# Another order of projections, turns and copies in the per-head loop of a gated delta-rule attention stage

## The edit

The bank of the second chunk's key-key product changes from b10 to b01. On TensorE, the turn of o (half 1) goes from before V half 0 to behind inner_x, V half 1 from before outer_w to behind it, G half 0 from before corner to behind the product u of chunk 0, and the key-key product of chunk 1 from there to behind the product o of chunk 0. ScalarE's list changes accordingly: silu V moves behind the copies of level 3, shape_o half 1 behind silu K, and the take of G half 0 behind the copy of u. On VectorE, gate_o moves behind first(0), and first(1) behind the computation of r.

```diff
@@ -1977,9 +1977,6 @@
             order[f"p{half}"] += [("k", p), ("q", p)] if more else []
             order[f"p{half}"] += [("o", h - 1)] if h >= 1 else []
             order[f"p{half}"] += [("v", p), ("g", p)] if more else []
-        if more:
-            order["b11"] += [("kk", p)]
-            order["b10"] += [("kk", p)]
         if h >= 0:
             order["b01"] += [("u", h)]
             order["b02"] += [("state", h)]
@@ -1987,7 +1984,8 @@
             order["b10"] += [("ks", h)]
             order["b12"] += [("qs", h)]
         if more:
-            order["b01"] += [("mT", p)]
+            order["b11"] += [("kk", p)]
+            order["b01"] += [("kk", p), ("mT", p)]
             order["b02"] += [("mT", p)]
         if h >= 0:
             order["b11"] += [("u", h)]
@@ -2016,7 +2014,7 @@
     S = range(SY)
     PAD = TAPS - 1
     Q, K, V, G = range(4)
-    KK_BANK, MT_BANK, U_BANK = ("b11", "b10"), ("b02", "b01"), ("b01", "b11")
+    KK_BANK, MT_BANK, U_BANK = ("b11", "b01"), ("b02", "b01"), ("b01", "b11")
     DONE_BEFORE = -1e30
     nth = l2_fill_counts()
     with Stage(nc, "l2_heads") as st:
@@ -2337,18 +2335,16 @@
                     project(p, Q, "q", 1)
                 inner_w(0, h)
                 inner_w(1, h)
-                if h >= 1:
-                    turn_o(h - 1, 1)
                 if more:
                     project(p, V, "v", 0)
                 inner_x(0, h)
                 inner_x(1, h)
-                if more:
-                    project(p, V, "v", 1)
+                if h >= 1:
+                    turn_o(h - 1, 1)
                 outer_w(0, h)
                 outer_w(1, h)
                 if more:
-                    project(p, G, "g", 0)
+                    project(p, V, "v", 1)
                 corner(0, h)
                 corner(1, h)
                 if more:
@@ -2358,10 +2354,12 @@
                 pe.wait_ge(read["b02"], nth["b02", "v", h])
                 multiply("b01", "u", h, lambda s: Y[0][:, s, :], lambda s: bv[0][:, s, :])
                 if more:
-                    key_key(1, p)
+                    project(p, G, "g", 0)
                 pe.wait_ge(read["b01"], nth["b01", "u", h])
                 multiply("b02", "state", h, lambda s: k_end[:, s, :], lambda s: u[0][:, s, :])
                 multiply("b00", "o", h, lambda s: qk[0][:, s, :], lambda s: u[0][:, s, :])
+                if more:
+                    key_key(1, p)
                 pe.wait_ge(read["b02"], nth["b02", "state", h])
                 multiply("b10", "ks", h, lambda s: cols(feat[K][h % 2], 1, s), lambda s: state[:, s, :])
                 multiply("b12", "qs", h, lambda s: cols(feat[Q][h % 2], 1, s), lambda s: state[:, s, :])
@@ -2506,13 +2504,12 @@
                 take_level(2, 1, h)
                 if more:
                     exps(p, 1)
-                if h >= 1:
-                    silu(h, V)
                 take_level(3, 0, h)
                 if more:
                     take(p, K, "k", 1)
                 take_level(3, 1, h)
                 if h >= 1:
+                    silu(h, V)
                     act.wait_ge(read["b12"], nth["b12", "o", h - 1])
                 scaled("b02", "k_end", h, k_end, 0, TO_END)
                 if more:
@@ -2527,19 +2524,20 @@
                     shape_o(h - 1, 0)
                 if more:
                     take(p, Q, "q", 1)
-                if h >= 1:
-                    shape_o(h - 1, 1)
-                if more:
                     take(p, V, "v", 0)
                 take_x(0, h)
                 take_x(1, h)
                 if more:
                     silu(p, K)
+                if h >= 1:
+                    shape_o(h - 1, 1)
+                if more:
                     take(p, V, "v", 1)
-                    take_gate(p, 0)
                 take_corner(0, h)
                 take_corner(1, h)
                 whole("b01", "u", h, u[0])
+                if more:
+                    take_gate(p, 0)
                 whole("b02", "state", h, state)
                 scaled("b12", "qs", h, o_state, 1, FROM_START)
                 if more:
@@ -2691,12 +2689,11 @@
                     convolve(p, K, 2)
                 take_w("w64", 0, h)
                 take_w("w64", 1, h)
-                if late:
-                    gate_o(h - 1)
                 if more:
                     convolve(p, Q, 0)
                     first(0, p)
-                    first(1, p)
+                if late:
+                    gate_o(h - 1)
                 dve.wait_ge(filled["b00"], nth["b00", "o", h])
                 dve.tensor_copy(tiles(o[:], 0), bank[0][0][:]).then_inc(read["b00"], 1)
                 if more:
@@ -2709,6 +2706,7 @@
                                                     in1=bv[1][:, s, :], op0=ALU.mult, op1=ALU.add)
                 last.then_inc(read["b10"], 1)
                 if more:
+                    first(1, p)
                     convolve(p, Q, 2)
                     convolve(p, V, 0)
                 dve.wait_ge(read["b12"], nth["b12", "qs", h])
```

## What the kernel has to compute

```python
def _causal_depthwise_conv(x, w, b):
    S = x.shape[1]
    xp = jnp.pad(x, ((0, 0), (K - 1, 0), (0, 0)))
    y = b
    for j in range(K):
        y = y + xp[:, j:j + S, :] * w[:, j]
    return y
...
q = jax.nn.silu(_causal_depthwise_conv(x @ Wq, qcw, qcb)).reshape(B, S, NH, D)
k = jax.nn.silu(_causal_depthwise_conv(x @ Wk, kcw, kcb)).reshape(B, S, NH, D) * D ** (-0.5)
v = jax.nn.silu(_causal_depthwise_conv(x @ Wv, vcw, vcb)).reshape(B, S, NH, D)
def step(St, inp):
    q_, k_, v_, a_, b_ = inp
    sk = jnp.einsum('bhij,bhj->bhi', St, k_)
    err = sk - v_
    Sn = a_[..., None, None] * St - b_[..., None, None] * err[..., None] * k_[..., None, :]
    o_ = jnp.einsum('bhij,bhj->bhi', Sn, q_)
    return (Sn, o_)
...
o = layernorm(o) * ln_w + ln_b
g = jax.nn.sigmoid(x @ Wg).reshape(B, S, NH, D)
return (o * g).reshape(B, S, NH * D) @ Wo
```

## Baseline

| | |
|---|---|
| time, median of 3 | 2385.9 us (2385.44 to 2386.05) |
| profiled execution | 2380.56 us, span 2378.8 us, mean granted clock 0.896 |
| stretch 1130 to 1820 us (most of the stage) | PE busy 639.50 of 690.00 us, DVE 444.31, ACT 453.13, POOL 143.12; granted clock 0.99 |
| projection matmul, L2165 | 624 ns each, PE busy 255.5 us in all |
| take: L2390 and L2391 | 590 and 793 ns each |
| one convolution step, L2565 | 1280 ns |
| silu, L2403 | 1059 ns |

### One profiled run, no edit

One profiled execution on the slowest core, in us unless ns is written; L12 is line 12 of the kernel. 1 busy time (PEld: TensorE's weight loads), 2 busy tenths in 40 slices (PEclk: granted clock), 3 DMA queues, 4 the chain that ended last, 5 costly groups with the idle time before them and its releaser, 6 DMA issues. The chain is left out here.

```text
span 2378.8 us, 52405 instructions
## 1 busy us (share of the span) xinstructions
PE 1954.3 (82%) x21291; PEld 1343.8 (56%) x21293; DVE 1212.6 (51%) x3208; ACT 836.8 (35%) x1973; POOL 469.8 (20%) x544
## 2 busy tenths in 40 slices
PE   7984779897999887656899999999998797559568
PEld 3542554565777564434666666666767665336445
DVE  6657541443564337524566666666665156252541
ACT  1112321221552222222676676576674022200120
POOL 0002410331000333541121221221220025400200
PEclk9997989896999998766999999999998898669679
DMA  4000000431500516742010010010000146350000
GB/s 156 0 3 11 1 5 1 159 144 38 213 1 15 166 47 193 246 141 78 20 39 21 21 39 21 21 39 21 21 21 3 36 157 222 128 163 3 10 6 19
DMA packets 55235, 157.39 MB, mean 66 GB/s; under 512 B 12803, under 2 KB 29785, under 8 KB 50726
## 3 DMA queue, kind: packets, MB, share of 16 engines
q1 hardware_dynamic: 43014, 126.74, 15.5%
q0 software_dynamic: 9888, 25.20, 3.2%
q10 hardware_dynamic: 2096, 2.10, 0.4%
HBM read 115.36 MB, written 40.48 MB: 66 GB/s over the span
## 5 line engine op out<-in xcount | busy, mean ns | idle before, releaser
L2165 PE MATMUL l_heads_ps_p<-xnT,l_heads_w 128*128 128x512 f32 x512 | 255.5, 624 | 8.1 <-DMA l_heads_w<-in_l_w_heads 8.1
L2565 DVE SCALAR_TENSOR_TENSOR l_heads_taps<-l_heads_padded,l_heads_conv,l_heads_taps 128x1024 f32<-128x1024 f32 x144 | 183.0, 1280 | 9.2 <-ACT l_heads_taps L2391 8.5
L2165 PEld LDWEIGHTS l_heads_ps_p<-xnT,l_heads_w 128*128 128x128 f32 x512 | 88.9, 192 | 80.3 <-issue 64.7
L206 PE MATMUL norm_turn<-zeros,ident 128*128 128x512 f32 x120 | 68.0, 724 | 56.9 <-PEq L60 56.9
L2740 POOL TENSOR_TENSOR l_heads_e<-l2a_table,l_heads_row 128x512 f32<-128x512 f32 x32 | 33.4, 1044 | 388.6 <-DVE l_heads_first L2576 383.3
L197 ACT ACT_TABLE_LOAD x10 | 12.8, 1283 | 244.6 <-PEq L60 244.6
L578 POOL TENSOR_TENSOR l_qkv_by_sin<-l_qkv_raw,l_qkv_angle 128x512 f32<-128x512 f32 (+1 forms) x16 | 23.2, 1452 | 315.0 <-ACT l_qkv_raw L566 311.7
L379 PE MATMUL l_ffn_a_ps_w<-l_ffn_a_term,ident 128*128 128x512 f32 x240 | 77.1, 474 | 8.5 <-DVE l_ffn_a_term L477 8.5
L206 PEld LDWEIGHTS norm_turn<-zeros,ident 128*128 128x128 f32 x120 | 26.9, 234 | 92.4 <-issue 92.4
L2391 ACT ACTIVATE l_heads_taps<-l_heads_ps_p,l_heads_conv 128x512 f32<-128x512 f32 x96 | 76.1, 793 | 0.0
L2390 ACT COPY l_heads_padded<-l_heads_ps_p 128x512 f32<-128x512 f32 x96 | 56.6, 590 | 51.7 <-PE l_heads_ps_p L2165 51.7
(11 more groups left out here) (692 smaller groups left out, 4886.1 us busy)
## 6 DMA issues: line engine op xcount, KB each, us to landing
l_results<-zeros SPq DMA_DIRECT2D x24, 512.0 KB, 6.1
l_ffn_a_w_in<-in_l_in_w SPq DMA_DIRECT2D x8, 1536.0 KB
l_ffn_b_w_in<-in_l_in_w SPq DMA_DIRECT2D x8, 1536.0 KB
l_heads_w<-in_l_w_heads SPq DMA_DIRECT2D x16, 512.0 KB
l_heads_row<-l_rows SPq DMA_DIRECT2D x16, 512.0 KB
l_ffn_a_w_out<-in_l_out_w SPq DMA_DIRECT2D x8, 768.0 KB
l_ffn_a_w_in<-l_results SPq DMA_DIRECT2D x8, 768.0 KB, 7.6
l_ffn_b_w_out<-in_l_out_w SPq DMA_DIRECT2D x8, 768.0 KB
```

What stands on the lines that cost most here:

```text
L206: pe.matmul(turn[:, i % KC, (i // KC) % HALVES, :], core.ident[:], core.zeros[:, 0:HALF], start=True, stop=True)
L2165: mm = pe.matmul(ps_p[half][:], w[b][:, which, c, :], core.xnT[:, c, half * HALF:(half + 1) * HALF], start=(c == 0), stop=(c == KC - 1))
L2565: dve.scalar_tensor_tensor(out=taps[which][:], in0=padded[which][:, :, j:j + SEQ], scalar=conv[p % 2][:, which, j:j + 1], in1=taps[which][ ...
```

## Expected

It took TensorE's own queue to bound the stage. New waits of 4.0 us less 1.5 removed, plus 0.7 for silu V, made 3.2 us a head, 45 us over 14 heads: forecast 2430 us, range 2404 to 2448.

## Timing with the edit

Change in run time: +2.5%.

The changed kernel took 2444.2 us (median of 8, 2438.86 to 2456.41) against 2385.7 us for the kernel before (median of 8, 2382.28 to 2395.04): ratio 1.0247, 95% interval 1.0224 to 1.0271. It is slower by 58.6 us. Its profiled execution took 2438.45 us (span 2436.7), that of before 2380.56 us.

What follows compares the result with a forecast made beforehand.

Steps and rivals of the forecast that it cites:

- The chain for bank p1: Before V half 1, TensorE waits 2.6 to 2.7 us a head: ScalarE needs about 6.8 us, TensorE has 4.2 of work.
- The wait for the corner copies: Before the first key-key product, TensorE waits 1.3 us more a head, as ScalarE's two corner copies end late.
- The removed waits: TensorE's waits at the turn of o half 1 and the first key-key product, 1.5 us a head, both go.
- Silu V with its table load: On ScalarE, 2.35 us moves in front of the k_end scaling, delaying the turn of the values; 0.7 us a head charged.
- The way to the other side: Waits partly replace TensorE's 0.8 us sequencer gaps and ScalarE empties p1 early: about 2364 us; chance of faster 0.06.

## Looking back

### Why the prediction was right, and what it left out

The measured 2444.2 us lies in the forecast range of 2404 to 2448 us, and slower was the forecast; the likeliest value, 2430 us, was 14 us short.

- **Main cause.** Moving the projection of V half 1 behind outer_w, and ScalarE's shape_o half 1 behind silu K, makes TensorE wait for ScalarE in every head, and TensorE's clock falls in or behind the idle time of most heads and slows what comes next. With the upper half of the change alone (turn of o, V half 1, shape_o, silu V) the kernel took 2439.2 us, with the lower half alone (G half 0, the key-key product of chunk 1, and what goes with them) 2403.8, with both 2444.2, before 2385.7. About 2.5 us a head are waits and 1.75 us a head are the lower clock: with six products that nobody reads put into TensorE's wait in front of V half 1, which left the other waits as long as they were or longer, the kernel took 2418.4 us, and its loop ran at a granted TensorE clock of 0.99 instead of 0.94 (1.00 is 2.4 GHz, 0.50 is 1.2 GHz).
- **The chain for bank p1: right.** V half 1 is projected into bank p1, which ScalarE empties by shape_o half 1. The prediction added take of V half 0, six small copies, silu K and shape_o to 6.8 us from the start of V half 0, against 4.2 us of TensorE work, and forecast 2.6 to 2.7 us of waiting; its four terms as written (3.24, 1.6, 1.05 and 0.78) sum to 6.67. The trace after the change shows V half 1 starting 6.67 us after V half 0, so 2.5 us of waiting: 1.49 for bank p1, and the rest in front of and inside outer_w. That the chain is on the path was shown by swapping shape_o and silu K alone, which took the kernel to 2417.9 us.
- **The wait for the corner copies: somewhat too high.** Between the corner products and the first key-key product 1.3 us of waiting was forecast, from 4.2 us of ScalarE work behind the start of V half 1 against 2.9 of TensorE; its terms (3.24 and 0.8) sum to 4.04. With the wait in front of V half 1 filled, so with the clock up, it was 4.00 us in the head shown and the wait 0.94 us (14.2 us in all for 15 such waits). In the changed kernel itself it is 11.0 us for 15, because the slower V half 1 gives ScalarE time: in the one head where V half 1 ran at full speed the wait is 0.94 us there too, in a head where it took 3.05 us the wait is 0.55.
- **The removed waits: half right.** Two waits of before, 1.5 us a head together, were to go. The 13.2 us of the turn of o half 1 went. The key-key product's 8.7 us did not; the prediction counted it as removed and charged 1.3 us a head in its place, so 0.7 more than before. With the clock up it was 0.4 more (the corner step 2.06 us instead of 1.66).
- **Silu V with its table load: about right, by one trace a kernel.** It was to move in front of ScalarE's k_end scaling and to hold up the turn of the values, whose bank that scaling empties; 0.7 us a head was charged. The turn of the values now waits for the scaling, 1.1 us a head (TensorE's step in front of it, level 4 of chunk 0, goes from 0.88 to 2.00). TensorE's own sequencer gaps in the small matmuls behind it are shorter in these traces: this stretch takes 3.75 to 4.09 us in the four kernels with silu V moved, 4.42 and 4.72 in the two without it. With Q half 1 behind it the net is 0.3 us a head in the changed kernel, and 0.6 to 0.8 in the three other kernels that have silu V moved. The two kernels without it (the one before, and the one with the lower half alone) differ by 0.4 us over the same steps, so the net is not known more finely than that, and silu V alone was not tried.
- **The step that was missing: the clock.** The sum held the lengths of waits and nothing for what follows them. The waits came to about 2.5 us a head where 3.2 was forecast, 10 us too much over 14 heads, and the clock brought 1.75 us a head that was not forecast, 25 us; the two leave the forecast 14 us short. That it came so near is luck in part, as the two errors have opposite signs; that the kernel is slower, and through the p1 chain above all, is not: with the clock up it still took 2418.4 us. Before the change the granted clock was 0.99 over the loop, although TensorE waited 0.5 to 1.2 us at several places in a head; after it, 0.94. In one head of the changed kernel TensorE was busy 2.19 of 4.30 us, with waits of 0.47, 0.15 and 1.49 us close together, and the 4.20 us behind them ran at 0.59: V half 1 took 3.05 us instead of 1.98. By the Trainium skill (TensorE: Matmul & The Clock Gate, "A second HAM failure mode: psum-queue depth-cycling"), short idle times between groups of matmuls, if frequent enough, let the clock swing between its two levels. The traces agree: no single wait in this stretch was over 1.5 us, and filling the last one brought the clock back to 0.99. The same waits did not do it every time: in one of 14 heads V half 1 ran at full speed.
- **The way to the other side did not come about.** It was that ScalarE would find time to empty p1 early, for 2364 us. ScalarE works through its list in order, and 20.9 us of waiting over 14 heads, 1.5 in each, says that it never did. Its other part, that waits would stand in for the sequencer's gaps, is seen for 0.8 us a head at most.

### What to carry to other kernels

When a consumer moves in one engine's list, add up the releasing engine's whole list from the same starting point to the release: here 6.7 to 6.8 us of ScalarE against 4.2 us of TensorE gave the wait of 2.5 us to within 0.2 us. Then look at how the remaining waits lie: several of them close together on TensorE, each small, cost here another 70% of their length (1.75 us on top of 2.5) through the clock of the work behind them. To see whether that is so, fill the wait with spare products: if the kernel gets faster although it has more to do, and the granted clock rises with it, it was the clock.

### What the runs showed of the hardware

**The clock falls behind clustered short waits, in most heads but not in all.** Added TensorE work made the kernel 26 us faster (2444.2 to 2418.4 us), with the mean clock of the loop going from 0.94 to 0.99. In the changed kernel the clock was at the lower level for some time in 13 of heads 1 to 14; with the wait filled it was in two of them, and before the change in one. With shape_o half 1 in front of silu K, which leaves the same wait of 0.5 us in each head, V half 1 was slow in six of 14 heads. With the lower half alone, where no wait for p1 arises but the wait for the corner copies is longer, the loop ran at 0.97. What mix of waits is enough for the clock to fall was not measured.

**GpSimd slowed beside VectorE.** GpSimd's subtractions prepare the exponentials' arguments. Those for the first of the two sets of exponentials, one a chunk, took 1044 ns in the mean before the change. In the changed kernel, and in the kernel with the lower half alone, they took 1.8 us (groups of GpSimd, changed kernel first, then the lower half alone, then the upper half alone):

```profile
L2738 POOL TENSOR_TENSOR l_heads_e<-l2a_table,l_heads_row 128x512 f32<-128x512 f32 x32 | 57.9, 1809 | 482.2 <-DVE l_heads_first L2574 477.1 <-DMA l_heads_row<-l_rows 5.1
```

```profile
L2739 POOL TENSOR_TENSOR l_heads_e<-l2a_table,l_heads_row 128x512 f32<-128x512 f32 x32 | 57.9, 1808 | 443.9 <-DVE l_heads_first L2575 438.9 <-DMA l_heads_row<-l_rows 5.0
```

```profile
L2739 POOL TENSOR_TENSOR l_heads_e<-l2a_table,l_heads_row 128x512 f32<-128x512 f32 x32 | 33.3, 1042 | 440.3 <-DVE l_heads_first L2575 435.3 <-DMA l_heads_row<-l_rows 5.1
```

VectorE's first(0) and first(1) release these two subtractions. The lower half of the change puts gate_o behind first(0), and first(1) just before two convolution steps. In the timeline of the changed kernel they run side by side, gate_o (L2642) with the subtraction of chunk 0, the two convolution steps with that of chunk 1:

```profile
1416.87 1.22 DVE L2642 SCALAR_TENSOR_TENSOR l2a_oT<-l_heads_gate,l_heads_shaped 128x1024 f32<-128x1024 f32 x1
1417.10 1.89 POOL L2738 TENSOR_TENSOR l_heads_e<-l2a_table,l_heads_row 128x512 f32<-128x512 f32 x1 [27.28 <-DVE l_heads_first L2574]
...
1424.04 3.26 DVE L2563 SCALAR_TENSOR_TENSOR l_heads_taps<-l_heads_padded,l_heads_conv,l_heads_taps 128x1024 f32<-128x1024 f32 x2
1424.20 2.01 POOL L2738 TENSOR_TENSOR l_heads_e<-l2a_table,l_heads_row 128x512 f32<-128x512 f32 x1 [4.43 <-DVE l_heads_first L2574]
```

The subtractions took 1.89 and 2.01 us there. The two convolution steps took 3.26 us, where one takes 1.28 alone. By the Trainium skill (GPSIMD Engine Reference, "1. Specifications"), GpSimd's interfaces to SBUF are shared with VectorE, and VectorE instructions with two SBUF inputs contend for them; gate_o and these steps have two, and the trace agrees. No cost of it shows in the time: in the waits of the changed kernel TensorE waits neither for a convolution nor for GpSimd.
